# Half of the x loads move from SyncE's DMA queue to ScalarE's

**Profiler page.** The page is one execution under the profiler, slowest core; times in us unless marked ns, Lnnn a source line. Parts: engine busy times, 40 slices in busy tenths (PEclk is TensorE's granted clock), DMA queues, the critical chain, the costliest instruction groups (busy, mean ns, idle before and its releaser), DMA issues.

```text
span 537.0 us, 6748 instructions
## 1 busy us (share of the span) xinstructions
PE 373.8 (70%) x1556; PEld 140.2 (26%) x1581; DVE 441.0 (82%) x756; ACT 375.5 (70%) x206; POOL 0.2 (0%) x4
## 2 busy tenths in 40 slices
PE   3766777677767777776777677767777776777683
PEld 1322222222222222222222222222222222222232
DVE  6699878887888788878878887888788878888885
ACT  5766776777677767777776777677767777777783
POOL 0000000000000000000000000000000000000000
PEclk9998999999999999999999999999999999999997
DMA  8999999999999999999999999999999999999990
GB/s 345 408 425 419 417 423 420 420 419 420 421 420 418 420 421 421 418 421 420 419 421 421 420 418 421 421 421 419 420 421 421 419 421 420 420 419 421 420 348 5
DMA packets 36822, 217.90 MB, mean 406 GB/s; under 512 B 4272, under 2 KB 4400, under 8 KB 12240
## 3 DMA queue, kind: packets, MB, share of 16 engines
q1 hardware_dynamic: 36816, 217.83, 98.5%
HBM read 217.81 MB, written 0.00 MB: 406 GB/s over the span
## 4 chain that ended last, share of the span: by engine, by line
DMA 87%; ACT 9%; issue 1%; SPq 1%; DVE 1%; PE 0%; ACTq 0%; DVEq 0%
DMA x_int<-x_t 87%; ACT x_bf L225 9%; SPq L154 1%; DVE top_of_row L376 0%; SPq L157 0%; PE acc_hm L448 0%; ACTq L223 0%; DVE xv L363 0%; DVE low_sb L361 0%; PE acc_lc L449 0%; ACT mid_sb L235 0%; DVE top_bits L311 0%; ACTq L224 0%; PE count_ps L465 0%; DVE row_wide L378 0%
## 5 line engine op out<-in xcount | busy, mean ns | idle before, releaser
L225 ACT CAST x_bf<-x_int 128x2048 bf16<-128x2048 int32 (+1 forms) x200 | 371.7, 1860 | 151.7 <-DMA x_int<-x_t 150.9
L424 PE MATMUL acc_hm<-x_bf,w_bf 128*128 128x512 bf16 x767 | 231.9, 384 | 153.6 <-ACT x_bf L225 139.7
L311 DVE TENSOR_TENSOR top_bits<-top_bits,x_bf 128x2048 uint16<-128x2048 uint16 (+1 forms) x200 | 240.2, 1201 | 16.2 <-ACT x_bf L225 0.9
L424 PE MATMUL acc_lc<-x_bf,w_bf 128*128 128x512 bf16 x745 | 224.6, 381 | 0.1
L424 PEld LDWEIGHTS acc_hm<-x_bf,w_bf 128*128 128x128 bf16 x768 | 60.2, 98 | 290.7 <-ACT x_bf L225 228.5
L424 PEld LDWEIGHTS acc_lc<-x_bf,w_bf 128*128 128x128 bf16 x768 | 75.5, 98 | 92.0 <-issue 2.2
L277 DVE CAST w_bf<-v_raw 128x512 bf16<-128x512 f32 x48 | 20.5, 427 | 66.7 <-DMA v_raw<-v_main 66.7
L289 DVE TENSOR_TENSOR w_bf<-v_rest,w_bf 128x512 bf16<-128x512 f32 x48 | 33.2, 693 | 0.0
L282 DVE TENSOR_REDUCE v_sum<-v_sq 128x8 f32<-128x512 f32 (+1 forms) x49 | 33.2, 677 | 0.0
L278 DVE TENSOR_TENSOR v_sq<-v_raw 128x512 f32<-128x512 f32 x48 | 32.9, 685 | 0.0
L280 DVE TENSOR_TENSOR v_rest<-v_raw,w_bf 128x512 f32<-128x512 f32 x48 | 32.9, 685 | 0.0
(11 more groups left out here) (34 smaller groups left out, 19.2 us busy)
## 6 DMA issues: line engine op xcount, KB each, us to landing
x_int<-x_t SPq DMA_DIRECT2D x192, 1024.0 KB, 19.0
v_raw<-v_main SPq DMA_DIRECT2D x48, 260.0 KB, 16.9
x_int<-x_t SPq DMA_DIRECT2D x6, 512.0 KB, 13.8
x_int<-x_t SPq DMA_DIRECT2D x2, 160.0 KB, 10.8
v_raw_tail<-v_tail SPq DMA_DIRECT2D x1, 227.5 KB, 19.2
g_sb<-g_bias SPq DMA_DIRECT2D x1, 0.5 KB, 19.6
out<-y_sb SPq DMA_DIRECT2D x1, 4.0 KB, 1.4
```

What stands on the lines that cost most here:

```text
L225: nc.scalar.copy(x_bf[k][0:rows, 0:width], x_int[k][0:rows, 0:width]).then_inc(x_converted, 1)
L311: nc.vector.tensor_tensor(top, top, x_bf[k][0:rows, 0:width].bitcast(U16), ALU.max).then_inc(x_checked, 1)
L424: mm = nc.tensor.matmul(acc[h][:, :], cols, x_bf[k][:, at:at + BANK], start=start, stop=False)
```

**Old kernel.**

| what | value |
|---|---|
| time, median of 3 runs | 539.0 us (538.78 to 539.49) |
| span of the profiled execution | 537.0 us |
| busy: TensorE, VectorE, ScalarE | 70%, 82%, 70% |
| DMA queue q1, share of 16 engines | 98.5% |
| chain that ended last | DMA x_int<-x_t 87%, ScalarE's conversion 9% |
| bytes moved | 217.90 MB, mean 406 GB/s |

**Task.**

```python
def setup_inputs(seed=0):
    x = jax.random.randint(key, (1024, 50000), 0, 2, jnp.int32)   # r_x
    # V (50000, 64) f32, bias (50000, 1) f32, g_bias a scalar
...
    xf = x.astype(V.dtype)
    xv = xf @ V
    sum_sq = jnp.sum(xv * xv, axis=-1)
    sq_sum = xf @ jnp.sum(V * V, axis=-1)
    second_order = 0.5 * (sum_sq - sq_sum)
    linear = g_bias + xf @ bias
    return linear + second_order[:, None]
```

**Modification.** Body 0, all V loads and the tail stay with SyncE. From body 1 on, SyncE loads the even x slots alone. ScalarE issues the load into an odd slot right after its conversion of the chunk that follows that slot's chunk, so one conversion later than the slot comes free. ScalarE's loop is peeled at its last body as well.

```diff
@@ load_body (SyncE)
-                    if not first:
-                        sp.wait_ge(x_converted, (body - 1) * BODY_CHUNKS + k + 1)
-                    load_x(x_landed, body, k)
+
+                    if first or k % 2 == 0:
+                        if not first:
+                            sp.wait_ge(x_converted, (body - 1) * BODY_CHUNKS + k + 1)
+                        load_x(x_landed, body, k)
@@ ScalarE
-            for k in range(BODY_CHUNKS):
-                convert(0, k, True)
-            with act.Fori(1, BODIES) as body:
+            def reload(body, k):
+
+                act.wait_ge(x_converted, (body - 1) * BODY_CHUNKS + k + 1)
+                act.dma_start(x_int[k][:, :], x_main[body * BODY_CHUNKS + k, :, :]).then_inc(x_landed[k], 16)
+
+            def convert_body(body, first, final):
                 for k in range(BODY_CHUNKS):
-                    convert(body, k, False)
+                    convert(body, k, first)
+                    if k == 0 and not first:
+                        reload(body, BODY_CHUNKS - 1)
+                    if k > 0 and k % 2 == 0 and not final:
+                        reload(body + 1, k - 1)
+
+            convert_body(0, True, False)
+            with act.Fori(1, BODIES - 1) as body:
+                convert_body(body, False, False)
+            convert_body(BODIES - 1, False, True)
```

**Forecast.** The prediction took the DMA engines to bound the kernel from start to tail, at 420 GB/s. With no byte or packet removed, its terms summed to zero change from 539 us; it forecast 538.5 us, between 532 and 542 us.

**Outcome.** The kernel needs nearly the same time, 0.38% more.

The changed kernel took 541.0 us (median of 6 runs, 540.87 to 541.93) and the kernel before 539.09 us beside it (6 runs, 538.78 to 540.3). The ratio is 1.0038, with a 95% interval of 1.0027 to 1.0049: slower by 0.4%, about 2 us. The profiled execution has a span of 539.2 us, against 537.0 us.

A forecast was written before the change was run, and what follows sets the result against it.

The forecast's parts named there:

- the rate and the issues: Steady stretches: 420 GB/s and bytes unchanged; ScalarE's two conversions and one issue take 4.1 us against about 5.3 us of arrivals.
- odd chunks land early: Loads in two queues: odd chunks may land ahead of even ones for a while; conversions go in order, no time change.
- the work behind the last landing is unchanged: End of kernel: first loads, tail and work after the last landing stay as before, adding zero to 539 us.
- the total is still set by bytes: Whole kernel: even if odd chunks land ahead of even ones, bytes set the total time; zero change.
- The gain that was given some weight: Beside V loads: second queue's packets fill a third of 14 us lost, giving 534 us; chance of faster 0.34.
- The time lost there: Beside V loads: each costs 0.91 us against 0.61 us for its bytes, 0.3 us lost 48 times, 14 us in all.
- The loss that was given as the strongest: Transfers: alternating between two queues lowers the rate 1%, 420 to 416 GB/s, giving 544 us; chance of slower 0.22.

**Why the prediction was wrong.**

The forecast was 538.5 us, with no change as its sum. Measured were 541.0 us against 539.09 us.

**Right: the rate and the issues.** It was said that the kernel is bound by the DMA engines and that a second queue changes neither bytes nor rate, and that ScalarE has time for the issues. The rate stayed at 420 GB/s, the share at 1.02, and an issue on ScalarE took 0.34 us, beside 0.33 us on SyncE. The Trainium skill, "DMA: Bandwidth & Descriptors", section "Issuing engines are not separate DMA queues", says that DMAs started by ScalarE, SyncE or GpSimd all run on the same 16 DMA engines and interleave there. The trace agrees, with 420 GB/s from one queue and from two.

**Right: odd chunks land early.** It was said that they may land ahead of even ones. They do: in the median they landed 9.2 us after the issue, while even chunks still took 19.0 us. The same page, section "Queues, rings and completion order", says that an engine takes turns between the queues it has work for. The landing times fit that, and no run here shows the turns themselves.

**Wrong: that the work behind the last landing is unchanged.** This is the step that failed. From "the total is still set by bytes" it was concluded that the order of landing doesn't matter. The order decides how much work can be done before the last byte is there. At the end of the main part, chunk 184 landed at 504.1 us. By then two odd chunks behind it had landed (185 at 496.7 us and 187 at 500.6 us), and the greater part of a third must have been there too (189, landed at 505.5 us). So the conversion of chunk 184 began at 504.09 us in place of 497.08 us, and every later chunk had to follow in order. The engines behind can catch up only by what they are faster than the DMA. Four chunks and their V arrive in 10.6 us at 420 GB/s. ScalarE converts them in 7.6 us, and TensorE multiplies them in 6.9 us at the full clock. VectorE needs 5.2 us for their maxima and 4.0 us for the split of V, so it can catch up only 1.4 us in each group. Of the 7.0 us, 2.9 were left at the last three conversions (526.01 and 523.07 us), and 2.6 at the last sum of the accumulators (530.24 and 527.65 us). The run ended 2.2 us later in the profile and 1.9 us later by the medians.

**The main cause is shown by two runs.** With only the last body's x loads returned to SyncE's queue, and all earlier odd loads still on ScalarE's, the kernel took 539.36 us, the time of the kernel before (ratio 1.0002, 0.9993 to 1.0011). With only the last body's four odd loads on ScalarE's queue it took 541.19 us, the whole loss (ratio 1.0035). So the loss lies in the last body's odd loads landing out of the order in which they are used, and not in the alternation of the queues, the issues on ScalarE or the start of the second queue in the 22 bodies before.

**The rivals.** The gain that was given some weight, a second queue that fills the time lost beside V loads (down to 534 us), didn't appear: V and x together still came at 420 GB/s. The time lost there was also put too high. It was read from one pair of neighbouring spacings, 2.38 and 3.29 us. From 60 to 480 us of the kernel before, conversions with only an x load between them start 2.47 us apart in the mean (2.35 to 2.50), which is 425 GB/s, and those with a V load between them 3.22 us. So a V load costs 0.75 us, 0.13 us more than its bytes take at that rate, and 48 of them lose about 6 us and not 14 us. The loss that was given as the strongest, a rate lower by 1%, didn't appear either. The result lay near the upper end of the range for a reason that it didn't contain.

**How much of it is the clock stays partly open, but most of the loss remains without it.** Behind the gap at 501.8 to 506.1 us TensorE ran at 1.2 GHz until 511.0 us, and 12 pairs of matmuls took 5.2 us, where they take 2.6 us at 2.4 GHz. With 18 spare matmuls in the gap the clock stayed high, and the output's store was issued 1.3 us earlier in the profile (533.41 and 534.73 us). Of these 1.3 us, 0.8 us are the last eight matmuls, which took 1.83 us at half clock and 1.02 us at the full one, and 0.5 us lie before the last sum of the accumulators (530.24 and 529.73 us). VectorE then carried the end, being busy almost without a gap from 499.6 us to behind 529 us. A run with the same instructions and one-column matmuls, at half clock about half as long, issued the store at 533.50 us and took 538.44 us against 537.94 us, with intervals that overlap. So the half clock is worth at most about 1.3 us of the way to the store. The kernel with one queue and the same peeled TensorE code (one-column matmuls) issued its store at 531.56 us, 1.85 us ahead of the two-queue kernel that had the full clock throughout; the two took 0.9956 and 0.9983 of the kernel before, which is 1.5 us. So most of the 1.9 us is there without any half clock. How much the half clock adds isn't settled.

**What to carry to other kernels.**

When the transfers set the pace and the work takes them in a fixed order, keep them in one queue at the end, or hand the last stretch back to one. Here a second queue gave no more bandwidth, 420 GB/s with one and with two, and its shorter line let later data pass the data that was needed next. In the middle of this kernel that cost nothing that the runs show, since the engines behind had slack, but at the end what had piled up was paid, less what they could catch up. Give a control to any experiment that adds instructions: here a peeled loop with 18 tiny matmuls moved the time as much as the change under study. And read a rate from many spacings, not from two.

**What was not expected of the hardware.**

The end behind the last work depends on TensorE's code ahead of it. After the peeled body (and 18 one-column matmuls that nothing uses) had been added to TensorE's program, the kernel before fell from about 539.4 to 536.53 us (ratio 0.9956, 0.9943 to 0.9970). The stretch from the issue of the output's store to the end of the span was 2.3 us and not 5.7 us. In the kernel before, a 0.02 MB instruction load on queue q8 stands in that stretch, between 533 and 534 us. With the added code it stands between 520 and 521 us, where the engines still carry data, and no other on q8 takes its place before the end. So the load was not saved but came earlier, where it cost nothing that the time shows. All engines but GpSimd end with a conditional block for wide inputs, which these inputs skip by a branch. The Trainium skill, "Runtime: NRT & Kernel Launch", section "Instruction fetch mechanics", says that a taken branch to a target outside the window of loaded code forces a fetch before execution can go on. The late load and the longer end of the kernel before would fit such a fetch. That the load belongs to TensorE is concluded from the edit, which touched its code alone, and that it is this branch's was not traced.

The clock followed the same rhythm in the steady part, and there it was free. In the changed kernel TensorE was busy for 0.57 us between 310 and 315 us, ran at a granted clock of 0.51 between 315 and 320 us, and was back at 1.00 between 320 and 325 us. Its mean over 200 to 400 us was 0.88, and still 420 GB/s were taken in.
